# Row maxima laid by DMAs from ScalarE's queue, keys projected first, and the last pair's sums and products in parts

## What was changed

`turn_max` and `evict_max` go; `lay_max` writes the two parts of the maximum (`m2`, one value in each of 112 partitions) into two rows of `qt` by two DMAs that ScalarE issues. The row scores of the next pair wait for `max_ready`. For the first turn the keys are projected ahead of the values, splits and loads are reordered, the keys are laid into `kk` before the queries, and GpSimd sets the constant rows. The amounts of projection between the scores of a pair are set anew. For the last pair the sums and the products with the values are made in three parts.

```diff
@@ -194,19 +194,19 @@
         LAST = T - 1
 
 
-        LO_V = (0, 3, 5)
+        LO_V = (0, 1, 3, 5)
 
         def low_split(b, i):
             if b == 0:
                 if i in LO_V:
                     return c_lo_ready_v, LO_V.index(i) + 1
-                return c_lo_ready, (1, 2, 4).index(i) + 1
-            return c_lo_ready, 3 + (b - 1) * NP + i + 1
+                return c_lo_ready, (2, 4).index(i) + 1
+            return c_lo_ready, 2 + (b - 1) * NP + i + 1
 
 
         def parts(t):
             if t == 0:
-                return ("k", 0), ("v", 0), ("v", 1), ("k", 1), ("v", 2), ("k", 2)
+                return ("k", 0), ("k", 1), ("v", 0), ("k", 2), ("v", 1), ("v", 2)
             return ("k", 0), ("k", 1), ("k", 2), ("v", 0), ("v", 1), ("v", 2)
 
...
@@ -257,26 +257,26 @@
             load_piece(0, 0)
             load_piece(0, 1)
             sp.dma_start(const_sb[:, :], constants).then_inc(consts_loaded, 16)
+            load_piece(0, 2)
             sp.dma_start(wv_raw[:, 0], wvT[:, 0]).then_inc(wv_loaded[0], 16)
-            load_piece(0, 2)
             load_piece(0, 3)
+            load_piece(0, 4)
+            sp.dma_start(mask_i, maskT).then_inc(mask_loaded, 16)
+            load_piece(0, 5)
             sp.dma_start(x_raw, xT).then_inc(x_loaded, 16)
             sp.dma_start(wq_raw, wqT.rearrange("p (k n) -> p k n", k=KT)).then_inc(wq_loaded, 16)
-            sp.dma_start(mask_i, maskT).then_inc(mask_loaded, 16)
-            load_piece(0, 4)
-            load_piece(0, 5)
             sp.dma_start(wk_raw[:, 1:NG], wkT[:, 1:NG]).then_inc(wk_loaded[1], 16)
             sp.dma_start(wv_raw[:, 1], wvT[:, 1]).then_inc(wv_loaded[1], 16)
             sp.wait_ge(mask_ready, 1)
-            sp.wait_ge(consts_set, 1)
+            sp.wait_ge(rows_set, 1)
             sp.dma_start(kk[100:100 + B, 0].bitcast(F32), mask_bias).then_inc(mask_loaded, 16)
             for j in range(NJ):
                 sp.dma_start(kk[KR:KR + 1, j].bitcast(F32), mask_bias[0:1]).then_inc(mask_row_loaded[j], 16)
-            sp.wait_ge(q_lo_ready, NG)
-            load_queries(0)
             sp.wait_ge(mask_loaded, 32)
             for j in range(NJ):
                 load_keys(0, j)
+            sp.wait_ge(q_lo_ready, NG)
+            load_queries(0)
             for i in range(NR):
                 load_piece(1, i)
...
@@ -372,25 +372,21 @@
                     pe.wait_ge(qt_ready, t + 1)
                 if t == 0:
                     pe.wait_ge(q_raw_ready, NG)
+                    pe.wait_ge(rows_set, 1)
                 if u:
-                    pe.wait_ge(max_row_ready, u)
+                    pe.wait_ge(max_ready, u)
                 q = qt[0:KR + 1, t % 2, j].rearrange("p h l -> p (h l)")
                 for c in range(NQ):
                     mm = nc.tensor.matmul(ps_rows[0:PW, c, 0:SQ], q, kk[0:KR + 1, j, c * SQ:(c + 1) * SQ],
                                           start=True, stop=True)
                 mm.then_inc(rows_done, 1)
 
-            def turn_max(u):
-                pe.wait_ge(max_ready, u + 1)
-                nc.tensor.matmul(ps_rows[KR:KR + 3, 0, 0:PW], m3[0:PW, u % 2], ident[0:PW, 0:PW],
-                                 start=True, stop=True, skip_group_check=True).then_inc(max_turned, 1)
-
             def score_keys(u, i):
 
                 t, j = divmod(u, NJ)
                 n = u * NSH + i
                 if i == 0:
-                    pe.wait_ge(max_row_ready, u + 1)
+                    pe.wait_ge(max_row_ready, 32 * (u + 1))
                 if n >= 2:
                     pe.wait_ge(exp_done, n - 1)
...
@@ -418,9 +414,27 @@
                             p_ring[0:SC, (t * NJ + j) % NPR, c],
                             start=(c == 0), stop=(c == NCH - 1), skip_group_check=True)
 
+            def times_v_group(t, j, i):
+
+                pe.wait_ge(exp_done, (t * NJ + j) * NSH + i + 1)
+                at = t % NG * P + 32 * j
+                for c in range(i * SH, (i + 1) * SH):
+                    nc.tensor.matmul(
+                        ps_o[32 * j:32 * j + 32, 0:PW], v_sb[0:SC, c, at:at + 32],
+                        p_ring[0:SC, (t * NJ + j) % NPR, c],
+                        start=(c == 0), stop=(c == NCH - 1), skip_group_check=True)
+
             def denominators(t):
-                pe.wait_ge(sum_ready, (t + 1) * NJ)
-                for j in range(NJ):
+                if t == LAST:
+
+                    for i in range(NSH):
+                        pe.wait_ge(sum_ready, t * NJ + 4 + i)
+                        mm = nc.tensor.matmul(
+                            ps_o[96:P, PW:2 * PW], ones[0:SC, 0:32],
+                            p_sum[0:SC, t % 2, 3] if i == 0 else p_sum[0:SC, (t + 1) % 2, i],
+                            start=(i == 0), stop=(i == NSH - 1), skip_group_check=True)
+                pe.wait_ge(sum_ready, t * NJ + 3 if t == LAST else (t + 1) * NJ)
+                for j in range(NJ - 1 if t == LAST else NJ):
                     mm = nc.tensor.matmul(
                         ps_o[32 * j:32 * j + 32, PW:2 * PW], ones[0:SC, 0:32],
                         p_sum[0:SC, t % 2, j], start=True, stop=True, skip_group_check=True)
...
@@ -439,48 +453,42 @@
                 if g == NG - 1:
                     mm.then_inc(out_done, 1)
 
+            project_k(0, 0)
+            project_k(0, 1)
+            project_v(0, 0, 8)
+            project_k(0, 2)
+            project_v(0, 8, 16)
+            project_q()
+            project_v(0, 16, 24)
+
+
             pe.wait_ge(consts_set, 1)
-            pe.wait_ge(consts_loaded, 16)
-            project_k(0, 0)
-            project_v(0, 0, 16)
-            project_k(0, 1)
-            project_v(0, 16, 24)
-            project_q()
-            project_k(0, 2)
-
-
             project_k(1, 0)
-            project_k(1, 1, range(0, 1))
             score_rows(0)
-            project_k(1, 1, range(1, 4))
+            project_k(1, 1)
             project_k(1, 2, range(0, 1))
-            turn_max(0)
-            project_k(1, 2, range(1, 2))
             score_keys(0, 0)
             score_keys(0, 1)
-            project_k(1, 2, range(2, 3))
+            project_k(1, 2, range(1, 2))
             score_keys(0, 2)
             score_rows(1)
-            project_k(1, 2, range(3, 4))
-            project_v(1, 0, 5)
-            turn_max(1)
-            project_v(1, 5, 7)
+            project_k(1, 2, range(2, 4))
+            project_v(1, 0, 4)
+            project_v(1, 4, 6)
             score_keys(1, 0)
             score_keys(1, 1)
-            project_v(1, 7, 8)
+            project_v(1, 6, 7)
             score_keys(1, 2)
             score_rows(2)
-            project_v(1, 8, 14)
-            turn_max(2)
-            project_v(1, 14, 15)
+            project_v(1, 7, 13)
+            project_v(1, 13, 15)
             score_keys(2, 0)
             score_keys(2, 1)
             project_v(1, 15, 16)
             score_keys(2, 2)
             score_rows(3)
-            project_v(1, 16, 22)
-            turn_max(3)
-            project_v(1, 22, 23)
+            project_v(1, 16, 21)
+            project_v(1, 21, 23)
             score_keys(3, 0)
             score_keys(3, 1)
             project_v(1, 23, 24)
...
@@ -490,52 +498,41 @@
                 u = (t - 1) * NJ
                 score_rows(u)
                 project_k(t, 0)
-                turn_max(u)
-                project_k(t, 1, range(0, 1))
+                project_k(t, 1, range(0, 2))
                 score_keys(u, 0)
                 score_keys(u, 1)
-                project_k(t, 1, range(1, 2))
+                project_k(t, 1, range(2, 3))
                 score_keys(u, 2)
-                project_k(t, 1, range(2, 3))
 
                 score_rows(u + 1)
                 project_k(t, 1, range(3, 4))
                 times_v(t - 2)
                 denominators(t - 2)
-                turn_max(u + 1)
                 project_k(t, 2, range(0, 1))
                 score_keys(u + 1, 0)
                 score_keys(u + 1, 1)
                 project_k(t, 2, range(1, 2))
                 score_keys(u + 1, 2)
-                project_k(t, 2, range(2, 3))
 
                 score_rows(u + 2)
-                project_k(t, 2, range(3, 4))
-                project_v(t, 0, 6)
-                turn_max(u + 2)
-                project_v(t, 6, 8)
+                project_k(t, 2, range(2, 4))
+                project_v(t, 0, 8)
                 score_keys(u + 2, 0)
                 score_keys(u + 2, 1)
                 project_v(t, 8, 10)
                 score_keys(u + 2, 2)
-                project_v(t, 10, 12)
 
                 score_rows(u + 3)
-                project_v(t, 12, 19)
-                turn_max(u + 3)
-                project_v(t, 19, 21)
+                project_v(t, 10, 22)
                 score_keys(u + 3, 0)
                 score_keys(u + 3, 1)
-                project_v(t, 21, 23)
+                project_v(t, 22, 24)
                 score_keys(u + 3, 2)
```

(90 more changed lines are left out.)

## The program it belongs to

```python
Q = (hidden_states @ Wq.T + bq).reshape(B, L, NH, HD)      # B 32, L 56, NH 32, HD 16
K = (vision_features @ Wk.T + bk).reshape(B, Vn, NH, HD)   # Vn 1500
Vv = (vision_features @ Wv.T + bv).reshape(B, Vn, NH, HD)
scores = jnp.einsum('blhd,bvhd->bhlv', Q, K) / np.sqrt(HD).astype(np.float32)
scores = jnp.where(mask, scores, -jnp.inf)
attn = jax.nn.softmax(scores, axis=-1)
ctx = jnp.einsum('bhlv,bvhd->blhd', attn, Vv).reshape(B, L, H)
attn_out = ctx @ Wo.T + bo
x = hidden_states + attn_out
mu = jnp.mean(x, axis=-1, keepdims=True)
var = jnp.mean(jnp.square(x - mu), axis=-1, keepdims=True)
return (x - mu) / jnp.sqrt(var + 1e-05) * ln_g + ln_b
```

## Where the time went without the edit

| what | us |
|---|---|
| time, median of 3 (lowest to highest) | 540.32 (539.5 to 541.71) |
| the profiled execution, time | 539.52 |
| its span on the slowest core | 537.7 |
| TensorE busy | 499.6 (93%) |
| VectorE busy | 370.7 (69%) |
| ScalarE busy | 201.7 (38%) |
| GpSimd busy | 65.8 (12%) |
| longest waits of TensorE: low context parts, keys in `kk`, low keys | 12.3, 7.1, 4.4 |

### One profiled run, no edit

The page is one execution under the profiler, slowest core; times in us unless marked ns, Lnnn a source line. Parts: engine busy times, 40 slices in busy tenths (PEclk is TensorE's granted clock), DMA queues, the critical chain, the costliest instruction groups (busy, mean ns, idle before and its releaser), DMA issues.

```text
span 537.7 us, 10642 instructions; the slowest of 8 cores (533.7 to 537.7 us)
## 1 busy us (share of the span) xinstructions
PE 499.6 (93%) x4528; PEld 430.4 (80%) x4528; DVE 370.7 (69%) x400; ACT 201.7 (38%) x390; POOL 65.8 (12%) x44
## 2 busy tenths in 40 slices
PE   0984599999999999999999999999999999999993
PEld 0973488888989798988889798989888888978772
DVE  7241268767687776769676777767786767688685
ACT  4241124235543333345433333354533333333331
POOL 2111000003330000004400000023400000010001
PEclk9996679999999999999999999999999999999996
DMA  7906644073815643254806452546617670616101
GB/s 228 271 13 130 178 87 88 6 169 102 181 31 116 174 95 79 60 130 111 189 1 144 148 129 44 113 86 146 143 24 165 142 171 3 137 37 145 49 2 34
DMA packets 22207, 57.80 MB, mean 107 GB/s; under 512 B 11080, under 2 KB 11208, under 8 KB 21904
## 3 DMA queue, kind: packets, MB, share of 16 engines
q1 hardware_dynamic: 22160, 57.12, 45.3%
HBM read 18.28 MB, written 0.46 MB: 35 GB/s over the span
## 4 chain that ended last, share of the span: by engine, by line
PE 83%; DVE 5%; DMA 5%; SPq 4%; issue 1%; ACT 1%; POOL 0%; ACTq 0%; DVEq 0%
PE ps_keys L399 14%; PE ps_o L416 8%; PE ps_rows L379 8%; PE ps_v L360 6%; PE ps_k L338 6%; PE ps_v L361 5%; PE ps_v L362 5%; PE ps_k L339 5%; PE ps_k L340 5%; DMA kk_sb<-k_hi_sb 3%; PE ps_k L360 3%; PE ps_rows L385 3%; PE ps_v L338 3%; PE ps_k L362 3%; PE ps_k L361 3%; PE ps_v L340 2%
## 5 line engine op out<-in xcount | busy, mean ns | idle before, releaser
L799 DVE TENSOR_REDUCE m_raw_sb<-ps_rows 112x1 f32<-112x1500 f32 x64 | 110.1, 1721 | 111.2 <-PE ps_rows L379 111.2
L811 DVE TENSOR_REDUCE p_sum_sb<-p_ring_sb 125x112 f32<-125x1344 f32 x64 | 160.6, 2510 | 1.6 <-ACT p_ring_sb L657 1.6
L657 ACT ACTIVATE p_ring_sb<-ps_keys 125x448 f32<-125x448 f32 x192 | 97.7, 545 | 74.2 <-PE ps_keys L399 74.1
L399 PEld LDWEIGHTS ps_keys<-qt_sb,kk_sb 99*125 99x125 f32 x768 | 99.9, 190 | 10.5 <-ACT p_ring_sb L657 4.4
L399 PE MATMUL ps_keys<-qt_sb,kk_sb 99*125 99x112 f32 x768 | 101.8, 269 | 1.3 <-ACT p_ring_sb L657 1.1
L360 PE MATMUL ps_v<-wv_hi_sb,c_hi_sb 128*125 128x256 f32 x248 | 75.4, 304 | 0.0
L361 PE MATMUL ps_v<-wv_lo_sb,c_hi_sb 128*125 128x256 f32 x248 | 70.3, 284 | 0.0
L362 PE MATMUL ps_v<-wv_hi_sb,c_lo_sb 128*125 128x256 f32 x248 | 70.1, 283 | 0.0
L338 PE MATMUL ps_k<-c_hi_sb,wk_hi_sb 128*128 128x500 f32 x124 | 53.7, 433 | 16.7 <-POOL c_lo_sb L945 12.3
L379 PE MATMUL ps_rows<-kk_sb,qt_sb 97*112 97x500 f32 x192 | 55.9, 400 | 7.1 <-DMA kk_sb<-k_hi_sb 7.1
L647 ACT CAST qt_sb<-ps_rows 3x112 fp32r<-3x112 f32 x64 | 15.6, 244 | 114.8 <-PE ps_rows L385 114.8
(11 more groups left out here) (74 smaller groups left out, 639.6 us busy)
## 6 DMA issues: line engine op xcount, KB each, us to landing
kk_sb<-k_hi_sb SPq DMA_DIRECT2D x128, 187.5 KB, 3.4
raw_sb<-ctxT SPq DMA_DIRECT2D x24, 500.0 KB, 6.5
kk_sb<-k_lo_sb SPq DMA_DIRECT2D x64, 187.5 KB, 3.4
q_sb<-q_nat_sb SPq DMA_DIRECT2D x48, 28.0 KB, 1.9
p_ring_sb<-wvT SPq DMA_DIRECT2D x2, 512.0 KB, 10.2
p_ring_sb<-wqT SPq DMA_DIRECT2D x1, 1024.0 KB, 9.1
wo_out_sb<-woT SPq DMA_DIRECT2D x1, 1024.0 KB, 7.6
p_ring_sb<-wkT SPq DMA_DIRECT2D x1, 768.0 KB, 11.7
```

What stands on the lines that cost most here:

```text
L399: mm = nc.tensor.matmul(ps_keys[n % 2][0:SC, c * PW:(c + 1) * PW], kk[0:KR + 3, j, at:at + SC], q, start=True, stop=True)
L657: nc.scalar.activation(p_ring[0:SC, u % NPR, i * SH:(i + 1) * SH], ps_keys[n % 2][0:SC, 0:SH * PW].rearrange("p (c n) -> p c n", c=SH), AC ...
L799: nc.vector.tensor_reduce(m, ps_rows[0:PW, :, 0:SQ], AX.XY, ALU.max).then_inc(raw_max_ready, 1)
L811: nc.vector.tensor_reduce(p_sum[0:SC, t % 2, j], p_ring[0:SC, u % NPR].rearrange("p c n -> p n c"), AX.X, ALU.add).then_inc(sum_ready, 1)
```

## Measured

The kernel now needs 26.0% more time.

The changed kernel took 682.16 us (median of 4, 677.76 to 687.73) against 539.96 us (539.5 to 541.71) for the kernel before in the same runs: 1.260 times as long, with a 95% interval of 1.252 to 1.268. In some executions, as in the one of 687.73 us, some cores show a lower granted clock and the time is longer; the ratios leave such executions out. The prediction was 547 us, range 522 to 566.

The account below looks back on a forecast made before the run. The prediction took TensorE, busy 93% of the span, to bound the kernel. Its terms, 13 + 20 us lost in waits less 11 at the start and 3 at the end, gave +19 us, cut to +7: 547 us, range 522 to 566.

Parts of the forecast that it names:

- TensorE bounds the kernel, and a turn of the maximum costs 0.45 us of it (29 us in all): TensorE, busy 93% of the span: taking the 64 turns of the maxima off it should free 29 us.
- The second DMA lands 2.5 us behind the maximum: Laying the maxima: query loads land in 1.9 us, issues stand 0.59 us apart, so the second lands some 2.5 us after.
- The middle 52 pairs wait 0.7 us each, the other twelve about 2 us: Key scores waiting for laid rows: less the turns saved, 13 us lost in the middle pairs and 20 us in the others.
- waits were priced at their own length: Wait terms for the key scores: 0.7 us or about 2 us per pair, less the turn, nothing added for the clock.
- Since waits overlap and so small a DMA may land sooner, I take +7 us: Last step of the sum, whole kernel: the likeliest change was set at +7 us instead of +19 us, giving 547 us.
- +19 us: Sum of the terms for the whole kernel: 13 + 20 us lost in waits, less 11 us at the start, 3 at the end.
- The start saves 11 us, the end 3 us: Start: keys first, ahead of query loads, saves about 11 us; end: shorter last sum and products in parts save 3 us.
- The other side: both DMAs within 1.7 us of the maximum, 520 us: Strongest case for faster: middle pairs wait for nothing, most of the 29 us is kept; faster by over 0.5% had chance 0.36.

## Afterwards

### Why the prediction was right in direction and wrong in size

Slower was forecast, but barely: 547 us against some 540 us, with a chance of 0.52. The measured time is 116 us beyond the upper end of the range.

**The main cause.** The kernel became 142 us slower because the key scores of a pair now wait for two DMAs that land later than the work between row scores and key scores lasts, and because each longer wait drops TensorE's clock to 1.2 GHz for the matmuls behind it. TensorE waited 100.2 us for these DMAs. With the DMAs and their wait taken out, and all matmuls left as they are, the kernel took 511.65 instead of 682.16 us: of the difference between the spans 92.6 us was idling and 79.4 us the same matmuls at a lower clock. With the DMAs issued but their rows not used it took 525.79 us, so at most 14 us are theirs when the key scores don't wait; the prediction priced them at nothing then.

**TensorE bounds the kernel, and a turn of the maximum costs 0.45 us of it (29 us in all).** Right. The kernel with the turns put back took 534.62 us and the one with neither turns nor DMAs 511.65 us, 23 us less. TensorE's busy time fell by 27.4 us, 0.43 us for each of 64 turns; part of that came back as waits for the exponentials (9.0 us in 10 waits).

**The second DMA lands 2.5 us behind the maximum.** Right where nothing else moves: in a quiet pair the key scores started 2.6 us behind it. Wrong as a figure for all pairs. With key loads in flight another pair took 5.05 us; over the 64 pairs it was 3.1 us in the median and 6.8 at most, and over all 128 DMAs the time from issue to landing was 1.9 us at least, 2.1 in the median and 6.2 at most. The forecast took the median of the query loads (1.9 us) and passed over their maximum on the same line, 3.4 us. With the key loads cut to 16 columns the waits fell from 100.2 to 74.9 us and the time to 634.77 us, and 22.8 of the 74.9 us stood in six pairs beside other loads of 256 to 1024 KB. The Trainium skill has both halves in DMA: Bandwidth & Descriptors: under Anatomy of one DMA, for DMAs that GpSimd issues, a fixed cost of about 2.0 us whatever the size, and under Issuing engines are not separate DMA queues that DMAs of all issuing engines share the same 16 engines and interleave. The trace agrees, here for DMAs of ScalarE: 0.4 KB took 2.1 us, and the rows came late beside SyncE's loads although ScalarE issued them.

**The middle 52 pairs wait 0.7 us each, the other twelve about 2 us.** This is the first term that was mis-sized. Read pair by pair from the timeline, the middle pairs waited 77 us or 1.5 us each, the first four 12.6 us or 3.2 each, the last eight 10.7 us or 1.3 each. That is 100 us where 60 were forecast (36 and 24). At full clock the maximum was ready 3.0 us after the row scores started and the work between the scores lasted some 5.1 us, near the forecast 3.0 and 4.8; what was off is the landing beside other loads: the 22 pairs over 4 us behind the maximum waited 68 us. That the other twelve pairs came to 23 us where 24 were forecast was luck: 5.5 of it is the first pair's wait for a maximum that VectorE took late.

**The main step that failed: waits were priced at their own length.** The sum had no term for the clock, though the rows of the kernel before already showed 0.68 in its idle stretch from 40 to 65 us. Behind a wait of 2.93 us the granted clock was 0.50 for the next 5.5 us; over the kernel this made 79 us, nearly as much as the waits. In four kernels with 44 to 100 us of such waits, the time lost was 1.5 to 1.6 times the wait against the kernel that issues the DMAs and doesn't wait for them, and 1.6 to 1.8 times against the one without DMAs. Even with 100 us of waits a sum without a term for the clock would still have been 79 us short.

**"Since waits overlap and so small a DMA may land sooner, I take +7 us."** Nothing in the rows supported this cut from +19 us, and both of its grounds were wrong: the smallest of 128 landings was 1.9 us, no sooner than the 28 KB query loads, and the waits added up.

**The start saves 11 us, the end 3 us.** With only these two parts of the change the kernel was 5.8 us faster (0.988 of before, 0.982 to 0.994). The end gave 1.9 us. The start gave 2.7 us up to the first turn of a maximum (60.25 us, before 62.96): the first row scores need both keys and queries, and with the keys laid first the twelve query loads simply came last on SyncE's queue, landing at 50.4 us. The row scores started at 51.59 us, 1 us later than before. The step missed was that one queue issues both, so their order alone shortens nothing that needs both.

**The other side: both DMAs within 1.7 us of the maximum, 520 us.** No landing was that quick; the shortest from issue was 1.9 us. The price of this case was about right: 511.65 us with nothing laid, and 525.79 us with the DMAs issued and not waited for.

**What stays open.** Some pairs were late with no data transfer near them; one took 4.04 us where only a 16 KB packet of instructions crossed. This was not isolated. With the row scores of the next pair moved ahead of the key scores, the kernel still took 1.097 times the kernel before: 44 us of waits were left, part of it because ScalarE issued the DMAs late, 1.6 us behind the maximum in the mean, behind other work in its in-order list. Whether a reordering of that list too would bring it under 540 us was not tried.

### What to carry to other kernels

Before work is taken off a busy engine and given to a DMA inside a dependence chain, compare the time from operand ready to landing, issue included and with the traffic that runs at that moment, with the work that lies between; the median of quiet transfers is only the floor. Where TensorE will wait, price the wait at more than its length: here 1.5 to 1.8 times, since the clock fell behind the longer ones. And saving 0.45 us of TensorE per step is worth it only if it does not put a latency of 2.5 us and more where a turn and a copy of 0.6 us together stood (the rows in place 1.27 us behind the maximum).

### What was unexpected in the hardware

- Two back-to-back DMAs of 112 values of 4 bytes took 1.16 us to issue from ScalarE in a quiet stretch and 1.98 us beside key loads; the median of one issue was 0.6 us.
- The shortest time to land was the same for 0.4 KB as for 28 KB, 1.9 us. Beside large loads of another issuing engine the 0.4 KB took up to 6.2 us.
- Behind a wait of 1.14 us the clock stayed at full speed; behind one of 2.93 us it was halved for 5.5 us.
